# Cross-attention and quantised feed-forward: the order ahead of the loop, the clearing of buffers, and which queue sends the maxima's rows

## The chip, the cores and the metric

One core of one Trainium2 chip. The metric is the device time of one execution in microseconds, as the median of several.

## The reference

x has 32 sequences of 64 tokens with 256 features, so 2048 rows; the context has 128 features a token. The layer adds to x a cross-attention of 32 heads with 8 features each, then a feed-forward network in quantised numbers:

```python
q = rope((layernorm(x) @ Wq), pos); k, v = split(ctx @ Wkv); k = rope(k, pos)
x = x + softmax(q k^T / sqrt(8)) v @ Wout + bout          # per sequence of 64 tokens, per head
h = relu(quant(layernorm(x), s1) @ quant(W1) + b1q)        # 4 bits, weight scale = max|W| / 7
x = x + quant(h, s2) @ quant(W2) + b2q
```

`rope` rotates pairs of features by angles that come from two positions of each token. The result has the shape of x, float32.

## The kernel before

The 2048 rows are 16 tiles of 128 tokens (two sequences each). Two stages matter here.

**Ahead of the loop** four wide blocks `n` of 512 tokens are worked off. TensorE makes the trigonometric tables (`tables`), transposes the normalised x (`x_transposes`), and projects keys, queries and values (`project_k`, `project_q`, `v_round`). VectorE multiplies by the tables (`products(n, w)`, w = 1 keys, 0 queries), GpSimd adds or subtracts the products (`rotate`), ScalarE rounds to float16 (`high_part`), and GpSimd or VectorE forms the rest (`q_low`, `k_low`). Both parts go to a scratch in HBM (`store_keys`, `store_queries`) in a layout that reads back with the head's features along the partitions. Beside this VectorE finds the maximum of each weight matrix (`weight_max`); TensorE transposes the maxima of the rows (`weight_max_rows`), VectorE reduces them (`weight_row_max`) and forms scales (`scales`). ScalarE scales the raw weights (`weight_scaled`). The raw weights lie in `raw`, which is the same memory as half 1 of the queries' array `qk[:, 1, 0]`. That array must be zero where a head group has no rows, so SyncE copies zeros around the shares by DMA: `zero_around(0)` early, `zero_around(1)` once the weights are scaled.

**The loop** has 16 phases `p`, one per tile, and is software-pipelined. In a step TensorE runs `max_logits` (a first look at the logits from the leading halves alone, for the maxima) for the newest phase, transposes the maxima of the phase before (`max_transpose`), computes `logits` of the phase two behind, `attend` three behind and `out_project` four behind. VectorE reduces the maxima (`reduces`, L934). ScalarE copies the row of maxima to `mrow` (`max_copy`, L610), and it goes by an 8 KB DMA into row 96 of the queries' array (`max_row`, L342), so that the next `logits` subtract it. ScalarE forms the exponents (L672) and their float16 parts (L685), GpSimd the rest of them (`low_part`, L510).

Each engine runs its instructions in the order written. All DMAs of the loop are issued by SyncE, also in a written order (`loads(it)`, with `extras(p)` for the stores of blocks 2 and 3), and SyncE stands still where a `wait_ge` is not yet met. A chunk `c` has 256 tokens, so two phases; its loads are `load_max_k`, `load_max_q`, `load_main_k` (three issues each) and `load_main_q` (six). The `logits` of phase p wait for the main loads of its chunk and for its row of maxima. Odd and even phases use the two halves of `mrow` and the semaphores `m_row[1]` and `m_row[0]`. `weights(step)` places small pieces of VectorE work in the loop: the biases' scaling in steps 1 to 3 (`weights(1)` stands ahead of the loop), the last low parts in step 2, the rounding of the weights in steps 4 to 7.

## Time and profile before

| | |
|---|---|
| runs of the kernel, median (lowest to highest) | 226.36 us (224.5 to 227.07) |
| the profiled execution, its time | 227.78 us |
| the profiled execution, its span | 226.0 us |
| mean granted TensorE clock, share of full | 0.879 |
| busy: TensorE, VectorE, ScalarE, GpSimd | 172.9, 164.1, 155.4, 143.8 us |
| moved by DMA | 33.88 MB |

The span runs from the first to the last instruction of the core. In a timeline each line is a run of like instructions on one engine; the bracket tells how long the engine idled ahead of it and what ended that. L numbers are lines of the kernel before. SPq and ACTq are the DMA issues of SyncE and ScalarE.

### The profile page before, as it was taken

The numbers are of one execution on the slowest core, as the hardware profiler recorded it, in microseconds if no ns is written. First come the engines' busy times: TensorE is split into PE (matmuls) and PEld (weight loads), VectorE is DVE, ScalarE is ACT, GpSimd is POOL, SyncE is SP. The second block draws the span as 40 slices with busy tenths as digits, with TensorE's granted clock in tenths as the row PEclk, the third lists the DMA queues.
The fourth block names the chain that finished last, engine by engine and source line by source line (L and its number), as shares of the span: only waits on it lengthen the run. The fifth ranks groups of instructions, "written<-read, shape, count | busy, mean of one in ns | idle before, by whom it ended". The sixth has DMA issues, their size and how long they took to land.

```text
span 226.0 us, 5524 instructions
## 1 busy us (share of the span) xinstructions
PE 172.9 (77%) x2077; PEld 116.6 (52%) x2082; DVE 164.1 (73%) x350; ACT 155.4 (69%) x262; POOL 143.8 (64%) x139
## 2 busy tenths in 40 slices
PE   0589898099735571999979769997988859799983
PEld 0264265046315451776657556675766725466663
DVE  2864999847996991578978736888975856859542
ACT  5957887514746832668869846887899986787850
POOL 5280757946193973558887845889988799075100
PEclk9999999669985555569999958999996988999999
DMA  6999996699808988944998997467460000011214
GB/s 145 313 397 335 238 226 200 132 174 321 144 0 232 216 146 178 222 77 100 188 223 203 201 200 162 102 163 130 127 118 7 1 0 3 0 46 49 93 46 139
DMA packets 32221, 33.88 MB, mean 150 GB/s; under 512 B 6348, under 2 KB 29028, under 8 KB 31972
## 3 DMA queue, kind: packets, MB, share of 16 engines
q1 hardware_dynamic: 31872, 33.33, 63.3%
q8 instruction: 16, 0.26, 0.6%
q10 hardware_dynamic: 324, 0.22, 0.3%
q14 instruction: 9, 0.07, 0.2%
HBM read 18.99 MB, written 8.39 MB: 121 GB/s over the span
## 4 chain that ended last, share of the span: by engine, by line
PE 26%; POOL 22%; DVE 19%; issue 16%; ACT 13%; ACTq 1%; DMA 1%; SPq 1%; POOLq 0%; DVEq 0%
POOL prod_or_out L510 9%; POOL proj_or_probs L510 7%; DVE prod_or_out L899 5%; PE ps L1384 5%; PE ps L1372 3%; PE ps L1302 3%; PE ps L1279 2%; ACT ctx_or_p L672 2%; PE ps L1166 2%; DVE nmax L934 2%; POOL x_sb L516 2%; PE ps L1256 2%; DVE v_all L826 2%; PE ps L1138 2%; ACT trig_or_ffn L730 2%
## 5 line engine op out<-in xcount | busy, mean ns | idle before, releaser
L672 ACT ACTIVATE ctx_or_p<-ps 128x512 f32<-128x512 f32 x64 | 37.4, 585 | 25.9 <-PE ps L1256 25.8
L934 DVE TENSOR_REDUCE nmax<-ps 128x8 f32<-128x512 f32 x64 | 42.2, 686 | 17.2 <-PE ps L1195 16.8
L510 POOL TENSOR_TENSOR proj_or_probs<-ctx_or_p,proj_or_probs 128x512 f16<-128x512 f32 x32 | 38.6, 1221 | 21.7 <-ACT proj_or_probs L685 21.7
L510 POOL TENSOR_TENSOR prod_or_out<-ctx_or_p,prod_or_out 128x512 f16<-128x512 f32 x32 | 37.0, 1175 | 5.7 <-ACT prod_or_out L685 5.7
L1256 PE MATMUL ps<-qk,k_st 97*64 97x192 f16 (+2 forms) x416 | 29.8, 264 | 13.2 <-issue 5.1
L1195 PE MATMUL ps<-qk,q_st 96*64 96x192 f16 (+2 forms) x416 | 29.5, 260 | 7.8 <-DVE nmax L934 7.6
L463 POOL TENSOR_TENSOR rot_or_w<-prod_or_out 128x512 f32<-128x512 f32 x16 | 21.0, 1333 | 20.1 <-DVE prod_or_out L899 20.1
L730 ACT ACTIVATE trig_or_ffn<-ps,b1u,sc 128x512 bf16<-128x512 f32 x32 | 23.0, 779 | 7.1 <-PE ps L1372 7.1
L1256 PEld LDWEIGHTS ps<-qk,k_st 97*64 97x64 f16 x416 | 17.2, 123 | 19.2 <-issue 12.0
L1195 PEld LDWEIGHTS ps<-qk,q_st 96*64 96x64 f16 x416 | 18.5, 125 | 16.1 <-issue 8.5
L899 DVE TENSOR_TENSOR prod_or_out<-ps,trig_or_ffn 128x512 f32<-128x512 f32 x32 | 19.8, 682 | 5.7 <-ACT trig_or_ffn L627 2.8
L1302 PE MATMUL ps<-wo,o_buf 128*128 128x256 f32 x64 | 21.5, 466 | 2.0 <-ACT o_buf L693 2.0
L685 ACT ACTIVATE proj_or_probs<-ctx_or_p 128x512 f16<-128x512 f32 x32 | 20.2, 630 | 1.0
L685 ACT ACTIVATE prod_or_out<-ctx_or_p 128x512 f16<-128x512 f32 x32 | 20.2, 630 | 1.0
L1384 PE MATMUL ps<-rot_or_w,trig_or_ffn 128*128 128x256 bf16 x128 | 16.1, 273 | 2.8 <-DVE trig_or_ffn L1068 2.8
L1166 PE MATMUL ps<-proj_or_probs,proj_w_or_b 128*128 128x512 f32 x32 | 16.8, 662 | 0.0
L1384 PEld LDWEIGHTS ps<-rot_or_w,trig_or_ffn 128*128 128x128 bf16 x128 | 12.2, 98 | 7.8 <-DVE trig_or_ffn L1068 4.5
L1302 PEld LDWEIGHTS ps<-wo,o_buf 128*128 128x128 f32 x64 | 12.7, 219 | 6.3 <-ACT o_buf L693 2.5
L1157 PE MATMUL ps<-ctx_or_p,proj_w_or_b 128*128 128x512 f32 x16 | 9.5, 726 | 8.3 <-DMA proj_w_or_b<-in_wk 8.3
L1068 DVE TENSOR_SCALAR trig_or_ffn<-trig_or_ffn 128x1024 bf16<-128x1024 bf16 x16 | 9.0, 566 | 9.1 <-ACT trig_or_ffn L730 9.1
L1279 PE MATMUL ps<-xln_or_v,proj_or_probs 128*128 128x36 f16 x384 | 12.7, 182 | 3.1 <-POOL proj_or_probs L510 3.1
L539 POOL TENSOR_TENSOR x_sb<-x_sb,proj_w_or_b 128x256 f32<-128x256 f32 x16 | 12.7, 822 | 3.7 <-DVE qk L1048 3.7
(128 smaller groups left out, 326.8 us busy)
## 6 DMA issues: line engine op xcount, KB each, us to landing
k_scr<-hl_or_h SPq DMA_DIRECT2D x12, 256.0 KB, 3.9
k_st<-k_scr SPq DMA_DIRECT2D x16, 176.0 KB, 3.9
qk<-q_scr SPq DMA_DIRECT2D x32, 88.0 KB, 4.5
xln_or_v<-v_all SPq DMA_DIRECT2D x16, 144.0 KB, 3.1
qk<-in_w SPq DMA_DIRECT2D x4, 512.0 KB, 10.3
out_y<-prod_or_out SPq DMA_DIRECT2D x8, 256.0 KB, 2.1
x_sb<-in_x SPq DMA_DIRECT2D x1, 1536.0 KB, 9.2
qk<-qk SPq DMA_DIRECT2D x1, 1536.0 KB, 13.8
```

What stands on the lines that cost most here:

```text
L463: nc.gpsimd.tensor_tensor(rot[w][:, h * WIDE:(h + 1) * WIDE], prod[:, 2 * h, :], prod[:, 2 * h + 1, :], op).then_inc(rot_half, 1)
L510: nc.gpsimd.tensor_tensor(p_lo[ph % 2][:, cols], p32[:, g, :], p_hi[ph % 2][:, cols], ALU.subtract).then_inc(plo_ok, 1)
L672: nc.scalar.activation(p32[:, g, :], ps[:, 2 + g % 2, :], ACT.Exp, scale=SM_SCALE).then_inc(exp_ok, 1)
L685: nc.scalar.activation(p_hi[ph % 2][:, 512 * g:512 * g + 512], p32[:, g, :], ACT.Copy).then_inc(phi_ok, 1)
L730: nc.scalar.activation(hq[n % 2][:, f, :], ps[:, 1 + (FT * n + f) % H_BANKS, :], ACT.Identity, scale=UA[:, 0:1], bias=b1u[:, f:f + 1]).the ...
L899: ins = V.tensor_tensor(prod[:, 2 * h + eo, :], ps[:, 2 + 2 * w + eo, :], cs[:, trg, n * WIDE:(n + 1) * WIDE], ALU.mult)
L934: V.tensor_reduce(nmax[:, ph % 2, HG * g:HG * g + HG], ps[:, g % 2, :].rearrange("p (h k) -> p h k", k=SEQ), AX.X, ALU.max, negate=True).t ...
L1166: ins = T.matmul(ps[:, 2 + eo, :], wq[:, k, eo * P:(eo + 1) * P], xT[:, n, k, :], start=(k == 0), stop=(k == KD - 1))
L1195: ins = T.matmul(ps[64 * s:64 * s + 64, g % 2, cols], q_st[b][0:KROWS, tr, c:c + SEQ], qk[0:KROWS, b, 1, heads, c:c + SEQ], start=True, st ...
L1256: ins = T.matmul(ps[64 * s:64 * s + 64, 2 + g % 2, cols], k_st[b][0:KROWS + 1, tr, c:c + SEQ], qk[0:KROWS + 1, b, 0, heads, c:c + SEQ], st ...
L1302: ins = T.matmul(ps[:, 7, 0:DIM], oT[:, e, :, :].rearrange("p s q -> p (s q)"), wo[:, e, :], start=(e == 0), stop=(e == 1))
L1384: ins = T.matmul(out, hq[n % 2][:, f, i * P:(i + 1) * P], w2q[:, f, :], start=(f == 0), stop=(f == FT - 1))
```

## The change

- TensorE: the trig transposes and `tables(0)` come ahead of `v_round(0)`; `x_transposes(0)` stands behind the trig transposes and writes other banks; `weight_max_rows` stands behind `project_q(2, 1)`.
- VectorE: it, not ScalarE, copies the transposed x of block 0; the last four `row_stats` stand behind the first products; `scales` and `products(2, 0)` change places; `k_low(3)` stands ahead of the loop; the biases are scaled in steps 3, 8 and 9.
- GpSimd: the memset of `xln_or_v` stands ahead of the last key rotation; six memsets (`clear`) zero the raw weights' memory part by part, each behind the scaling of that part.
- SyncE: no `zero_around(1)`; `load_main_q(1, 1)` waits for the memsets and stands ahead of the loop; the stores of block 3 are in steps 3 to 5 (before: 5 to 7); it sends only the odd phases' rows.
- ScalarE: it sends the even phases' rows, right behind their copy.

```diff
@@ SyncE
             def max_row(it, j):
                 sp.wait_ge(m_sb, 4 * it + j + 1)
-                sp.dma_start(max_row_of(j), mrow[:, j % 2, :]).then_inc(m_row[j % 2], 16)
+                if j % 2:
+                    sp.dma_start(max_row_of(j), mrow[:, j % 2, :]).then_inc(m_row[j % 2], 16)
...
-                if p in (5, 6):
-                    store_keys(3, p - 5)
-                if p == 7:
+                if p in (3, 4):
+                    store_keys(3, p - 3)
+                if p == 5:
                     store_queries(3)
...
                         load_max_k(chunk + 2, 0)
+                    extras(p)
                     max_row(it, 1)
...
-                if it == 0:
-                    sp.wait_ge(ld_zero, ZEROED + 16 * 4)
-                    load_main_q(1, 1)
...
             max_row(0, 1)
-            for ok in ws_ok:
-                sp.wait_ge(ok, 3)
-            zero_around(1)
             sp.wait_ge(keys_ok[1], KEY_STORES)
             sp.wait_ge(queries_ok[1], QUERY_STORES)
             sp.wait_ge(s_ps, 2 * GROUPS)
             load_max_k(2, 0)
             load_max_q(2, 0)
+            sp.wait_ge(zeros_ok, 8)
+            load_main_q(1, 1)
@@ GpSimd
+            def clear(i, first, last):
+                pool.wait_ge(ws_ok[i], 1 + max(first - 1, 0))
+                part = raw[:, i, :, :].rearrange("p h n -> p (h n)")[:, first * WIDE:last * WIDE]
+                pool.memset(part, 0.0).then_inc(zeros_ok, 1)
             for n in range(NWIDE):
+                if n == NWIDE - 1:
+                    pool.wait_ge(xT_ps, KD * NWIDE)
+                    pool.memset(xln_or_v[:, 0:WT * DIM], 0.0).then_inc(v_clear, 1)
+                    for i in range(2):
+                        clear(i, 0, 2)
                 rotate(n, 1)
...
                 if n == NWIDE - 1:
-                    pool.wait_ge(xT_ps, KD * NWIDE)
-                    pool.memset(xln_or_v[:, 0:WT * DIM], 0.0).then_inc(v_clear, 1)
+                    for i in range(2):
+                        clear(i, 2, 3)
                 rotate(n, 0)
...
             pool.wait_ge(rot_half, 4 * NWIDE)
+            for i in range(2):
+                clear(i, 3, 4)
@@ ScalarE
                 nc.scalar.activation(mrow[:, ph % 2, :], ps[0:HEADS, 7, DIM:DIM + P], ACT.Copy).then_inc(m_sb, 1)
+                if ph % 2 == 0:
+                    act.wait_ge(m_sb, p + 1)
+                    act.dma_start(max_row_of(ph), mrow[:, 0, :]).then_inc(m_row[0], 16)
...
             norm1(0)
-            xT_copy(0)
             act.wait_ge(trigT_ps, 1)
@@ VectorE
             for i in range(2 * WT, 3 * WT):
                 row_stats(i)
+            for k in range(KD):
+                dve.wait_ge(xT_ps, k + 1)
+                V.tensor_copy(xT[:, 0, k, :], ps[:, KD + k, :]).then_inc(xT_sb, 1)
             mean_over_deviation(1, WT, 2 * WT)
-            for i in range(3 * WT, TILES):
-                row_stats(i)
...
             products(0, 1)
+            for i in range(3 * WT, TILES):
+                row_stats(i)
...
             weight_row_max()
+            products(2, 0)
             scales()
-            products(2, 0)
             k_low(2)
...
             by_head(0, 1)
+            k_low(NWIDE - 1)
...
                 if step == 2:
-                    k_low(NWIDE - 1)
                     q_low(NWIDE - 1)
-                if 1 <= step < 4:
-                    biases(step - 1)
+                if step in BIAS_STEPS:
+                    biases(BIAS_STEPS.index(step))
...
-            weights(1)
             for it in range(TAIL):
@@ TensorE
             project_k(0)
-            pe.wait_ge(ld_id, 32)
-            x_transposes(0)
             pe.wait_ge(trig_ok, 2)
             pe.wait_ge(consts_ok, 4)
             for i in range(TILES):
-                ins = T.transpose(ps[0:24, 2 + i // 8, :].bitcast(bf16)[:, (i % 8) * P:(i % 8 + 1) * P],
+                ins = T.transpose(ps[0:24, i // 8, :].bitcast(bf16)[:, (i % 8) * P:(i % 8 + 1) * P],
                                   trig3[:, i, :], ident16[:, :])
             ins.then_inc(trigT_ps, 1)
+            pe.wait_ge(ld_id, 32)
+            x_transposes(0)
+            pe.wait_ge(trigT_sb, 1)
+            tables(0)
             pe.wait_ge(ld_wv, 16)
             v_round(0)
-            pe.wait_ge(trigT_sb, 1)
-            pe.wait_ge(xT_sb, KD)
-            tables(0)
...
-                if n == 2:
-                    pe.wait_ge(xT_sb, KD * 3)
-                    weight_max_rows()
                 project_q(n, 0)
...
                 project_q(n, 1)
+                if n == 2:
+                    pe.wait_ge(xT_sb, KD * 3)
+                    weight_max_rows()
```

## Rows read from the trace of the kernel before

**Rows 1.** The page: busy time (part 1), and granted clock in tenths (part 2).
```profile
PE 172.9 (77%) x2077; PEld 116.6 (52%) x2082; DVE 164.1 (73%) x350; ACT 155.4 (69%) x262; POOL 143.8 (64%) x139
...
PEclk9999999669985555569999958999996988999999
```

**Rows 2.** Timeline of the head: start us, us, engine, line, operation, idle before.
```profile
12.87 1.94 PE L1150 MATMUL ps<-ident,xln_or_v 128*128 128x128 f32 x8 [0.79 <-ACT xln_or_v L591]
...
16.66 1.87 ACT L621 ACTIVATE hl_or_h<-ps 24x2048 bf16<-24x2048 bf16 x1 [1.22 <-PE ps L1207]
...
20.74 2.48 DVE L899 TENSOR_TENSOR prod_or_out<-ps,trig_or_ffn 128x512 f32<-128x512 f32 x4 [2.84 <-ACT trig_or_ffn L627]
```

**Rows 3.** Timeline from 45 to 66 us.
```profile
45.01 0.48 PE L1183 MATMUL ps<-ident,wmaxp 128*128 128x128 f32 x1 [6.30 <-DVE wmaxp L850]
...
46.13 1.73 DVE L864 TENSOR_SCALAR sc<-wmaxa 128x2 f32<-128x2 f32 x1
...
50.64 2.48 DVE L899 TENSOR_TENSOR prod_or_out<-ps,trig_or_ffn 128x512 f32<-128x512 f32 x4 [2.52 <-PE ps L1166]
...
61.09 2.49 POOL L463 TENSOR_TENSOR rot_or_w<-prod_or_out 128x512 f32<-128x512 f32 x2 [5.53 <-DVE prod_or_out L899]
...
65.73 0.96 POOL L495 MEMSET xln_or_v<- 128x1024 f32 x1
```

**Rows 4.** Timeline: first logits matmuls of phases 0 to 5, 6, 8 and 9.
```profile
70.43 0.64 PE L1256 MATMUL ps<-qk,k_st 97*64 97x192 f16 x6 [2.75 <-DMA qk<-mrow]
...
76.11 0.64 PE L1256 MATMUL ps<-qk,k_st 97*64 97x192 f16 x6
...
90.30 0.64 PE L1256 MATMUL ps<-qk,k_st 97*64 97x192 f16 x6 [4.62 <-DMA qk<-q_scr]
...
98.78 0.64 PE L1256 MATMUL ps<-qk,k_st 97*64 97x192 f16 x6
...
104.47 0.41 PE L1256 MATMUL ps<-qk,k_st 97*64 97x192 f16 x6
...
110.29 0.41 PE L1256 MATMUL ps<-qk,k_st 97*64 97x192 f16 x6
...
117.77 0.41 PE L1256 MATMUL ps<-qk,k_st 97*64 97x192 f16 x6 [1.60 <-issue]
...
132.18 0.64 PE L1256 MATMUL ps<-qk,k_st 97*64 97x192 f16 x6 [3.31 <-issue]
...
139.53 0.41 PE L1256 MATMUL ps<-qk,k_st 97*64 97x192 f16 x6
```

**Rows 5.** SyncE's queue: timeline rows, then the loads' issues (min/median/max ns).
```profile
72.45 3.83 SPq L271 DMA_DIRECT2D qk<-qk  x4
...
82.22 3.89 SPq L329 DMA_DIRECT2D qk<-q_scr  x6
...
126.85 0.55 SPq L342 DMA_DIRECT2D qk<-mrow  x1
...
L329 SPq DMA_DIRECT2D qk<-q_scr x48: 303/421/1685, 44.6 to 163.8; - x48
```

**Rows 6.** Issue to landing: the 16 rows of L342, then DMAs of q_scr.
```profile
DMA to landing us min/median/max: 1.8/3.2/5.2
...
DMA to landing us min/median/max: 2.3/4.4/6.0
```

**Rows 7.** Timeline of ScalarE (issue, copy, gap) and of GpSimd.
```profile
1.20 0.87 ACTq L563 DMA_DIRECT2D prod_or_out<-in_sel  x1
...
123.49 0.25 ACT L610 ACTIVATE mrow<-ps 32x128 f16<-32x128 f32 x1
...
109.36 0.60 ACT L672 ACTIVATE ctx_or_p<-ps 128x512 f32<-128x512 f32 x1 [0.70 <-PE ps L1256]
...
77.00 2.13 POOL L510 TENSOR_TENSOR proj_or_probs<-ctx_or_p,proj_or_probs 128x512 f16<-128x512 f32 x1
...
116.51 1.15 POOL L510 TENSOR_TENSOR prod_or_out<-ctx_or_p,prod_or_out 128x512 f16<-128x512 f32 x1 [0.62 <-ACT prod_or_out L685]
```

More of the change, by code:

```diff
@@ L221, in _build @@
     ZEROED = 16 * 5
+    BIAS_STEPS = (3, 8, 9)
     PARTS2 = ((0, 2 * WT), (2 * WT, 3 * WT), (3 * WT, TILES))
@@ L265, in _, with zero_around @@
                              ).then_inc(ld_misc, 16)
-            def zero_around(array):
+            def zero_around():
                 for j in range(3):
@@ L270, in zero_around @@
                         if heads.stop > heads.start:
-                            sp.dma_start(qk[ROWS * j:ROWS * j + ROWS, array, 0, heads, :].rearrange("r h t -> r (h t)"),
+                            sp.dma_start(qk[ROWS * j:ROWS * j + ROWS, 0, 0, heads, :].rearrange("r h t -> r (h t)"),
                                          qk[ROWS * j:ROWS * j + ROWS, 0, 1, heads, :].rearrange("r h t -> r (h t)")
@@ L275, in _ @@
             sp.wait_ge(zeros_ok, 2)
-            zero_around(0)
+            zero_around()
             sp.dma_start(qk[0:KROWS, 1, 1, :, :].rearrange("r h t -> r (h t)"),
@@ L581, in xT_copy @@
                     act.wait_ge(xT_ps, KD * n + k + 1)
+                    act.wait_ge(xT_sb, KD)
                     nc.scalar.activation(xT[:, n, k, :], ps[:, k, :], ACT.Copy).then_inc(xT_sb, 1)
@@ L618, in _ @@
             norm1(0)
-            xT_copy(0)
             act.wait_ge(trigT_ps, 1)
-            nc.scalar.activation(trigT[:, :], ps[0:24, 2:4, :].bitcast(bf16).rearrange("p b n -> p (b n)"),
+            nc.scalar.activation(trigT[:, :], ps[0:24, 0:2, :].bitcast(bf16).rearrange("p b n -> p (b n)"),
                                  ACT.Copy).then_inc(trigT_sb, 1)
@@ L1143, in x_transposes @@
                 pe.wait_ge(xln_ok, n + 1)
-                if n:
+                if n > 1:
                     pe.wait_ge(xT_sb, KD * n)
@@ L1149, in x_transposes @@
                     for i in range(WT):
-                        ins = T.transpose(ps[:, k, i * P:(i + 1) * P], xln[:, i, k * P:(k + 1) * P], ident[:, :])
+                        ins = T.transpose(ps[:, k + (0 if n else KD), i * P:(i + 1) * P], xln[:, i, k * P:(k + 1) * P], ident[:, :])
                     ins.then_inc(xT_ps, 1)
```

## The prediction

> **What bounds the kernel.** I read the page first. No engine fills the span: TensorE has 77%, VectorE 73%, ScalarE 69%, GpSimd 64% [rows 1]. So the time sits in waits, and the order of the instructions decides. I then read the chain of work that ended last, in order of time, and the timeline along it. Three places stand out.
>
> (a) Head. The first rotary products start on VectorE at 20.74 after 2.84 us of idleness that ScalarE's table copy ends; the copy stands behind a 1.87 us copy of the transposed trig table at 16.66 [rows 2]. From 20.74 to about 39 VectorE has hardly a gap.
>
> (b) Middle. TensorE stands still for 6.30 us until 45.01, at the transpose of the weights' row maxima; `project_q(2, ·)` is written behind it. VectorE then waits 2.52 us for that projection and begins `products(2, 0)` at 50.64, and GpSimd waits 5.53 us before the next rotation at 61.09 [rows 3].
>
> (c) Steps. I take the first logits matmul (L1256) of each phase as a step's mark. Undisturbed, a step takes 110.29 − 104.47 = 5.8 us [rows 4]. From phase 1 to 2 it takes 14.2 (8.4 too much), 2 to 3 8.5 (2.7), 8 to 9 7.35 (1.5); ahead of phase 6 TensorE idles 1.60, ahead of phase 8 3.31 [rows 4]. The two of 2.7 and 1.5 have no idle gap of their own: they follow a long stall, and the granted clock stands at about half, 1.2 of 2.4 GHz, in those slices [rows 1].
>
> What ends the big gaps is SyncE's queue. Phase 2 waits for `load_main_q(1, 1)`, six issues that start at 82.22 and take 3.89; the last landed about 4.2 us later (90.30 − 86.11). Ahead of it in the queue stand four `zero_around(1)` issues of 3.83 in all and the loads of the next maxima [rows 4, 5]. Phase 8 waits for its maximum's row: sent at 126.85, the slowest of the 16 with 5.2 us to landing, so 132.05, and the logits start at 132.18 [rows 4 to 6]. ScalarE had copied the row at 123.49 [rows 7]; for 3 us it stood behind loads and stores. Phase 6 is the same pattern with 1.6 us idle [rows 4].
>
> **The change part by part.**
>
> *Head.* The trig transposes move ahead of the transposes of x and into other banks, and the latter's copy goes from ScalarE to VectorE. The trig transposes now stand behind 1.94 us of x transposes and their wait of 0.79 [rows 2]; without them the trig copy starts 2.7 earlier, about 14.0 in place of 16.66, and so do the tables. VectorE pays two 128x512 copies from PSUM; its nearest row is a product of 2.48/4 = 0.62, so 1.25 [rows 2]. Net 1.4; with the copies at half or double that, 2.1 or 0.2. The four `row_stats` that now stand behind the first products are only moved. I take 1.2 at VectorE's end of the head.
>
> *Middle.* `weight_max_rows` goes behind `project_q(2, 1)`. That projection now waits only for `products(1, 0)`, so it can run in the 6.30 us hole and be done by about 43. `products(2, 0)` then follows the weights' maximum on VectorE directly, and `scales` (it takes from 46.1 until VectorE falls idle at 50.64 − 2.52 = 48.1, so 2.0, of which 1.73 for one instruction) stands behind it. In place of 50.64, products begin at 46.1, 4.5 earlier, and with the head's 1.2 up to 5.7. `scales` is a delay for `k_low(2)`, which has VectorE busy until then anyhow. I take 5.5 for the first exponents; bounds: 3 (if only the hole's 2.52 is saved) and 6.5.
>
> *Memsets and zeroing.* Four DMAs (3.83 us of queue, 1 MB) are replaced by six GpSimd memsets. The row is 0.96 for 128x1024 [rows 3]; so two of 0.96 and four of about 0.5, 3.9 in all. The first two and the memset of `xln_or_v` run ahead of `rotate(3, 1)`, in the 5.53 us hole [rows 3]; they need ScalarE's first weight scaling and, on the shifted clock, end near 53.4 while the rotation is wanted at 55.5. The middle two take the place of the 0.96 memset ahead of `rotate(3, 0)`: no change. The last two lie in the wait for the first probabilities. Cost 0; without that cover 1 to 2 us. A GpSimd operation beside VectorE's low parts took 2.13 in place of 1.15 [rows 7]; at that ratio the middle pair costs 1 us more, which I keep as a bound. The Trainium skill (GPSIMD Engine Reference, Specifications) says that GpSimd's SBUF interface contends with VectorE instructions with two SBUF inputs; by it the pair would be late by that 1 us, and the 2.13 agrees with it.
>
> The moved memset also frees SyncE: `load_v(0, 0)` no longer waits for the memset at 65.73 [rows 3], and SyncE issues it near 55.6; the row of phase 0 goes from ScalarE near 57; the four key stores follow it, all before the second maximum's row exists (about 64.7). So they no longer lie in the queue where the rows are wanted.
>
> *Phase 2.* Behind the row of phase 1 stand now only `load_max_k(2)`, `load_max_q(2)` (three issues of 0.42 each, 1.3) and `load_main_q(1, 1)` (six, 2.5 to 3.89) [rows 5]. They issue from 65.5 to about 71 and land near 75. The logits of phase 1 come at 76.11 − 5.5 = 70.6 [rows 4], so those of phase 2 are wanted at 70.6 + 5.8 = 76.4. So the whole 8.4 goes; bounds 6 and 8.4. `k_low(3)` moves into an idle stretch ahead of step 2 and the bias steps to 3, 8 and 9, where VectorE has slack: nothing.
>
> *Rows 6 and 8 and the stores.* Even rows go from ScalarE right behind the copy, about 2.5 us ahead of where SyncE had them. The last six stores move two steps forward. Row 8 then lands by 5.2 after its sending, about when it is wanted. That gives back 1.6 + 3.3, and the slow step behind them, 1.5: 6.4. But the next thing late is the main load itself: row 5 or 7 on SyncE (0.6), two loads of 1.3, 2.5 for `load_main_q`, and its landing, which took 4.4 in the middle and 6.0 at most [rows 6]: 10 to 12 from the copy, against 2 × 5.8 less about 0.5. So I charge 1.0 at phase 6, where stores are near, and 0.4 at phase 8. Bounds for this item: 0 and 6.4. The step of 2.7 after phase 2 stays, since TensorE is as idle ahead of it as before (bound: another 2.7 gained).
>
> A row sent from another engine's queue might also land sooner than 5.2. The Trainium skill (DMA: Bandwidth & Descriptors, Queues, rings and completion order) has each DMA engine take turns between the queues; by it row 8 would land near the 1.8 of a quiet moment, and the 0.4 at phase 8 would not be due. No row of before can show this.
>
> *ScalarE's price.* Each even row costs a wait for the copy to finish (0.25) and an issue; the nearest rows are ScalarE's own issues of 0.87 and less and SyncE's 0.55 [rows 5, 7]. I take 0.55, so about 0.75 later for the exponents behind it. ScalarE idles 0.70 ahead of the last exponent of each step and GpSimd 0.62 ahead of its last low part [rows 7]; this hides all but 0.1 in five steps, 0.5 in all. In the last steps ScalarE has no gap, so row 14 costs its whole 0.75. Row 0 and 2 are covered by waits. Sum 1.3; bounds 0.5 and, at 0.87 + 0.25 with nothing hidden in six rows, 6.7.
>
> **Sum.** 5.5 + 8.4 + 6.4 − 1.4 − 1.3 = 17.6 us off. The profiled execution ran 227.78 with a span of 226.0; the median of the runs is 226.36. 226.36 − 17.6 = 208.8, so 209.
>
> **Rivals.**
> 1. The queue stays the bound (24%): odd rows and main loads on SyncE still come late at phases 5 to 9, and the 6.4 is not had. For it: steady traffic, landings up to 5.2 [rows 6]. Against: stores are ahead, and SyncE has four issues less. 5.5 + 8.4 − 1.3 = 12.6, so 214.
> 2. The head gives little (10%): `products(2, 0)` is held by something else, for instance `rotate(2, 1)` or the load of the maxima, and only 1.2 arrives: 17.6 − 4.3 = 13.3, so 213.
> 3. Slower (3%): ScalarE's issues stretch when traffic is dense, as one of SyncE's loads did to 1.69 [rows 5], and further for want of room in its queue, with the exponents behind each. It decides from (17.6 + 1.3) / 7 = 2.7 us per even row; at 3.2 it gives 230. Against it: the row's issue at 126.85, amid stores, took 0.55 [rows 5].
> 4. No change (4%): both 1 and 2, and each even row costs 1.5 us: 1.2 + 8.4 − 7 × 1.5 = −0.9, so 227.
> The forecast itself has 59%, with 205 to 213 as its own range.
>
> Range: 204.5 to 217; the low end has the 2.7 too and a cheaper ScalarE, the high end is rival 1 with 3 us of ScalarE on it. About 1% is what a measurement of this kernel can tell from no change. Faster 0.93, same 0.04, slower 0.03.
>
> **What would show it.** Tables near 17 and first products near 18; `products(2, 0)` near 46 or sooner with no TensorE gap of 6 us; first exponents near 65.5; phase 2's logits within 6 us of phase 1's; phases 6 and 8 without gaps over 1 us; ScalarE's exponents behind an even row 0.7 later than behind an odd one. I am wrong if phase 2 waits for `load_main_q(1, 1)` or for the maxima's loads, if an odd row comes late, or if GpSimd's memsets wait for ScalarE's scaling while a rotation stands behind them.

## The result, and the profile after

The changed kernel takes 217.61 us (median, 216.37 to 220.33) where the kernel before, run on the same chip, takes 226.72. The ratio is 0.961 with a 95% interval of 0.9555 to 0.9665: 3.9% faster. The forecast was 209.0 with a range of 204.5 to 217, so the direction was right and about half of the 17.6 us came, 9.1. The profiled execution took 217.08 us with a span of 215.3, which is 10.7 less than before. Some executions are about 1.5% or more slower than the fastest of the same kernel: the ratios leave them out, which leaves `row10_sync` and `rows_all_sync` one execution each (210.86 and 209.79 us) and no interval, and the profiled executions of the kernel before, of these two, of `stores_late` and of `half_and_late` are such slower ones.

The page after: busy time, then the granted clock in 40 slices.

```profile
PE 168.8 (78%) x2077; PEld 113.4 (53%) x2082; DVE 167.5 (78%) x352; ACT 154.6 (72%) x260; POOL 148.2 (69%) x145
...
PEclk9999999999855579999997698579999999999999
```

Against [rows 1] no engine's work changed much, so what was gained or lost is in waits and in the clock. The head and the middle, from the timeline after (start us, us, engine, line, operation, idle before):

```profile
16.46 1.27 DVE L942 COPY proj_or_probs<-ps 128x512 f32<-128x512 f32 x2
...
17.72 2.48 DVE L914 TENSOR_TENSOR prod_or_out<-ps,trig_or_ffn 128x512 f32<-128x512 f32 x4
...
42.23 0.32 PE L1199 MATMUL ps<-ident,wmaxp 128*128 128x128 f32 x1 [1.48 <-DVE wmaxp L865]
...
43.00 2.48 DVE L914 TENSOR_TENSOR prod_or_out<-ps,trig_or_ffn 128x512 f32<-128x512 f32 x4
...
58.63 0.99 POOL L489 MEMSET qk<- 128x512 f32 x2
...
59.59 3.47 POOL L462 TENSOR_TENSOR rot_or_w<-prod_or_out 128x512 f32<-128x512 f32 x2
...
60.04 1.89 DVE L855 TENSOR_TENSOR hl_or_h<-rot_or_w,hl_or_h 128x1024 f16<-128x1024 f32 x1
...
64.21 0.57 ACT L687 ACTIVATE ctx_or_p<-ps 128x512 f32<-128x512 f32 x1
```

The trig copy starts at 13.62 and the first products at 17.72, 3.0 earlier than in [rows 2]. The tables are there at 17.05; what the products still wait for is VectorE itself, whose two copies of x, 1.27, end at 17.73. The row maxima are transposed at 42.23 behind `project_q(2, ·)`, and `products(2, 0)` follow at 43.00, 7.6 earlier than in [rows 3]. The wide memsets lie ahead of the rotation at 53.99; GpSimd still idles 2.78 there and waits for VectorE's products, not for them. The middle pair (58.63) stands right ahead of the last rotation, and the last pair (63.11, 0.99) right ahead of the first low part. The first exponents come at 64.21, 6.9 earlier.

The steps, by the first logits matmul of phases 0, 1, 2, 3, 8, 9, 10 and 11 (same columns):

```profile
60.92 0.64 PE L1271 MATMUL ps<-qk,k_st 97*64 97x192 f16 x6
...
70.17 0.64 PE L1271 MATMUL ps<-qk,k_st 97*64 97x192 f16 x6
...
76.93 0.64 PE L1271 MATMUL ps<-qk,k_st 97*64 97x192 f16 x6
...
82.67 0.41 PE L1271 MATMUL ps<-qk,k_st 97*64 97x192 f16 x6
...
115.44 0.50 PE L1271 MATMUL ps<-qk,k_st 97*64 97x192 f16 x6 [2.39 <-DMA qk<-q_scr]
...
123.45 0.41 PE L1271 MATMUL ps<-qk,k_st 97*64 97x192 f16 x6
...
129.36 0.41 PE L1271 MATMUL ps<-qk,k_st 97*64 97x192 f16 x6
...
140.47 0.64 PE L1271 MATMUL ps<-qk,k_st 97*64 97x192 f16 x6
```

Set against [rows 4] (phases 3, 10, 11 and 15 of before are at 98.78, 145.34, 151.16 and 176.98; phase 15 after is at 167.12):

| stretch | before, us | after, us | gained | forecast |
|---|---|---|---|---|
| start to phase 1 | 76.11 | 70.17 | 5.9 | 5.5 |
| phase 1 to 2 | 14.2 | 6.8 | 7.4 | 8.4 |
| phase 2 to 3 | 8.5 | 5.7 | 2.7 | 0 (a bound: 2.7) |
| phase 3 to 10 | 46.6 | 46.7 | −0.1 | 5.0 |
| phase 10 to 11 | 5.8 | 11.1 | −5.3 | 0 |
| phase 11 to 15 and the end | 74.8 | 74.8 | 0 | about −1.3, the rows' price, in all steps |

The gain forecast ahead of phase 1 came, and most of that at phase 2. Two things are missing: the loop's gain at phases 6 to 9, and 5.3 us in a new hole after phase 10. This is the hole, in the timeline after:

```profile
124.13 0.54 ACTq L626 DMA_DIRECT2D qk<-mrow  x1
...
126.11 4.68 POOL L522 TENSOR_TENSOR prod_or_out<-ctx_or_p,prod_or_out 128x512 f16<-128x512 f32 x4 [0.51 <-ACT prod_or_out L700]
...
128.82 0.77 DVE L807 TENSOR_TENSOR mv<-bnst 128x8 f32<-128x8 f32 x1
...
129.79 1.02 DVE L816 TENSOR_TENSOR mv<-mv 128x8 f32<-128x8 f32 x1
...
130.75 0.72 POOL L528 TENSOR_TENSOR x_sb<-x_sb,bout 128x256 f32 x1
130.81 0.69 DVE L818 TENSOR_SCALAR ve<-ve 128x8 f32<-128x8 f32 x1
...
131.44 2.26 POOL L522 TENSOR_TENSOR proj_or_probs<-ctx_or_p,proj_or_probs 128x512 f16<-128x512 f32 x2
131.54 1.07 DVE L824 SCALAR_TENSOR_TENSOR ve<-mv,ve 128x8 f32<-128x8 f32 x1
...
133.26 0.64 PE L1211 MATMUL ps<-qk,q_st 96*64 96x128 f16 x6 [3.04 <-DVE nmax L949]
```

ScalarE sends row 10 at 124.13 for 0.54. GpSimd's low parts then run from 126.11 for 4.68 without a gap, up to the sum at 130.75. VectorE comes to the variance of the second norm at 128.82, in the middle of this. Seven instructions on 128x8 in a row take until 132.61, 3.8 us (three that take 0.16 are left out). Four of them are long, and each ends where an instruction of GpSimd ends: 129.59 (the third of four ends at 126.11 + 3/4 of 4.68 = 129.62), 130.81 (the end of the stream; 126.11 + 4.68 = 130.79), 131.50 (130.75 + 0.72 = 131.47) and 132.61 (131.44 + half of 2.26 = 132.57). Behind the variance stand the reductions of the maxima that free the banks of `max_logits`, so TensorE idles 3.04 until 133.26. Before, the same seven instructions ran for the most part in GpSimd's gap, from 145.12 to 145.75. From the timeline before:

```profile
144.99 0.17 DVE L792 TENSOR_TENSOR mv<-bnst 128x8 f32<-128x8 f32 x1
...
145.72 0.17 DVE L809 SCALAR_TENSOR_TENSOR ve<-mv,ve 128x8 f32<-128x8 f32 x1
145.75 1.16 POOL L510 TENSOR_TENSOR prod_or_out<-ctx_or_p,prod_or_out 128x512 f16<-128x512 f32 x1 [0.63 <-ACT prod_or_out L685]
```

They took 0.9 us in all, 0.16 to 0.17 each, and GpSimd's last low part followed at 145.75 after its gap of 0.63. The same collision stands elsewhere in the trace before, at two instructions of the biases. This is one of them, beside GpSimd's first four low parts:

```profile
72.68 6.45 POOL L510 TENSOR_TENSOR proj_or_probs<-ctx_or_p,proj_or_probs 128x512 f16<-128x512 f32 x4 [3.55 <-ACT proj_or_probs L685]
...
78.05 1.12 DVE L876 TENSOR_SCALAR b1i<-b1i 128x8 f32<-128x8 f32 x1
```

It ends at 79.17, GpSimd's stream at 79.13; in the changed kernel the same instruction takes 0.29. The view by stretches, after (the first line names the columns; PEclk is the mean granted clock):

```profile
core 0: us, PE busy (x) PEld busy (x) DVE busy (x) ACT busy (x) POOL busy (x), PEclk, DMA share, GB/s
...
132.00:138.00 6.00, 4.74 (x47) 3.09 (x48) 4.21 (x9) 1.44 (x3) 2.85 (x3) 0.56 0.98 191
138.00:141.00 3.00, 3.00 (x49) 2.22 (x50) 1.84 (x4) 1.70 (x4) 0.55 (x1) 0.50 0.46 60
```

After the hole TensorE runs at half clock, 1.2 of 2.4 GHz, up to about 143 (0.53 from 142 to 143, then 1.00). So a wait of 3.0 becomes a step of 11.1 in place of 5.8.

Last, the rows on ScalarE's queue, issue (min/median/max ns) and landing:

```profile
L626 ACTq DMA_DIRECT2D qk<-mrow x8: 510/533/608, 54.5 to 155.4; - x8
...
DMA to landing us min/median/max: 1.8/4.3/5.7
```

### The profile page after: what moved, and what is told of

Its sections match the earlier page's. It is cut to its first block, busy times and chain, and to the rows that moved or that the text cites. A ratio compares the mean times of both kernels' runs of the same rounds, so it can differ in the third digit from the quotient of the medians.

```text
span 215.3 us, 5529 instructions
## 1 busy us (share of the span) xinstructions
PE 168.8 (78%) x2077; PEld 113.4 (53%) x2082; DVE 167.5 (78%) x352; ACT 154.6 (72%) x260; POOL 148.2 (69%) x145
## 4 chain that ended last, share of the span: by engine, by line
DVE 26%; POOL 22%; PE 19%; issue 15%; ACT 9%; DMA 4%; SPq 1%; ACTq 1%; POOLq 0%; DVEq 0%
POOL proj_or_probs L522 8%; POOL prod_or_out L522 7%; DVE prod_or_out L914 7%; PE ps L1399 6%; DMA x_sb<-in_x 4%; POOL rot_or_w L462 3%; PE ps L1387 3%; ACT ctx_or_p L687 3%; PE ps L1317 3%; PE ps L1294 3%; DVE nmax L949 2%; DVE bnst L800 2%; DVE v_all L841 2%; DVE wmax L861 2%; POOL x_sb L528 2%
## 5 line engine op out<-in xcount | busy, mean ns | idle before, releaser
L949 DVE TENSOR_REDUCE nmax<-ps 128x8 f32<-128x512 f32 x64 | 42.2, 686 | 11.4 <-PE ps L1211 10.7
L522 POOL TENSOR_TENSOR proj_or_probs<-ctx_or_p,proj_or_probs 128x512 f16<-128x512 f32 x32 | 37.8, 1195 | 16.8 <-ACT proj_or_probs L700 15.2
L522 POOL TENSOR_TENSOR prod_or_out<-ctx_or_p,prod_or_out 128x512 f16<-128x512 f32 x32 | 38.1, 1203 | 5.4 <-ACT prod_or_out L700 5.3
L1211 PE MATMUL ps<-qk,q_st 96*64 96x192 f16 (+2 forms) x416 | 29.9, 264 | 11.1 <-DVE nmax L949 7.7
L1211 PEld LDWEIGHTS ps<-qk,q_st 96*64 96x64 f16 x416 | 18.6, 127 | 19.7 <-DVE nmax L949 10.3
L1317 PE MATMUL ps<-wo,o_buf 128*128 128x256 f32 x64 | 19.9, 437 | 2.0 <-ACT o_buf L708 2.0
L1182 PE MATMUL ps<-proj_or_probs,proj_w_or_b 128*128 128x512 f32 x32 | 15.2, 607 | 0.1
L1317 PEld LDWEIGHTS ps<-wo,o_buf 128*128 128x128 f32 x64 | 11.9, 206 | 6.0 <-ACT o_buf L708 2.5
```

Of the source, the lines that this page charges most:

```text
L522: nc.gpsimd.tensor_tensor(p_lo[ph % 2][:, cols], p32[:, g, :], p_hi[ph % 2][:, cols], ALU.subtract).then_inc(plo_ok, 1)
L949: V.tensor_reduce(nmax[:, ph % 2, HG * g:HG * g + HG], ps[:, g % 2, :].rearrange("p (h k) -> p h k", k=SEQ), AX.X, ALU.max, negate=True).t ...
L1211: ins = T.matmul(ps[64 * s:64 * s + 64, g % 2, cols], q_st[b][0:KROWS, tr, c:c + SEQ], qk[0:KROWS, b, 1, heads, c:c + SEQ], start=True, st ...
L1317: ins = T.matmul(ps[:, 7, 0:DIM], oT[:, e, :, :].rearrange("p s q -> p (s q)"), wo[:, e, :], start=(e == 0), stop=(e == 1))
```

## The experiments

Each is the changed kernel with one edit, except where it says otherwise. A ratio is against the kernel before, measured beside it. Phase marks are those of each profiled execution. `half_main_k` has two executions only, hence its wide interval.

| kernel | median us (lowest to highest) | ratio (95%) |
|---|---|---|
| the change | 217.61 (216.37–220.33) | 0.961 (0.9555–0.9665) |
| row10_sync | 214.92 (210.86–216.16) | none |
| rows_all_sync | 213.86 (209.79–216.01) | none |
| late_rows_sync | 211.82 (210.68–212.59) | 0.9424 (0.9353–0.9494) |
| before_act_rows | 226.62 (225.99–229.05) | 1.013 (1.0005–1.0254) |
| bias_even | 218.45 (216.7–219.5) | 0.9636 (0.9557–0.9716) |
| rows_and_bias | 210.55 (209.66–214.2) | 0.9288 (0.9235–0.9341) |
| stores_late | 219.12 (216.53–220.85) | 0.9625 (0.9527–0.9723) |
| half_main_k | 216.27 (215.22–217.31) | 0.9633 (0.9491–0.9775) |
| half_and_late | 207.94 (206.98–210.23) | 0.9149 (0.9107–0.9192) |
| zero_by_dma | 221.38 (220.11–225.81) | 0.9777 (0.9683–0.9871) |
| maxima_first | 221.59 (219.66–224.03) | 0.9743 (0.9649–0.9837) |
| klow_back | 218.78 (216.45–219.8) | 0.976 (0.9666–0.9854) |

**The hole after phase 10.** The theory: ScalarE's wait and issue shift GpSimd's stream against VectorE's small instructions. First row 10 alone goes back to SyncE.

```diff
-                if ph % 2 == 0:
+                if ph % 2 == 0 and p != 10:          # ScalarE
-                if j % 2:
+                if j % 2 or 4 * it + j == 10:        # SyncE
```

> The changed kernel, but the row of phase 10 alone is sent by SyncE again. Theory A (GpSimd collision): ScalarE's issue in step 10 to 11 delays GpSimd's low parts, so that they run without a gap just when VectorE does the seven small instructions of the second norm's variance, each of which then waits for a GpSimd instruction to end (3.8 us in place of 0.9, and a half clock behind it). Then this kernel has the variance in under 1.2 us, phase 10 to 11 takes about 6 us in place of 11.1, and the time falls from 217.6 to about 212.5. Theory B (the stretch at 128 to 133 has another cause, such as where the stores or the steps themselves now stand): no change, 217 to 218.

The timeline of this kernel around its step 11:

```profile
128.52 3.40 POOL L522 TENSOR_TENSOR prod_or_out<-ctx_or_p,prod_or_out 128x512 f16<-128x512 f32 x3
...
131.78 0.17 DVE L807 TENSOR_TENSOR mv<-bnst 128x8 f32<-128x8 f32 x1
...
132.50 0.17 DVE L824 SCALAR_TENSOR_TENSOR ve<-mv,ve 128x8 f32<-128x8 f32 x1
132.53 1.16 POOL L522 TENSOR_TENSOR prod_or_out<-ctx_or_p,prod_or_out 128x512 f16<-128x512 f32 x1 [0.62 <-ACT prod_or_out L700]
```

GpSimd's stream is one instruction shorter and has its gap, the variance takes 0.9 again, and the step from phase 10 to 11 takes 5.8 (126.40 to 132.13 is the one before; 132.13 to 137.95 this one). That one 8 KB send decides 5.3 us of the step here. The median of 214.92 is above the 212.5 expected, with one execution at 210.86; the kernel before took 227.57 beside it. All four times lie below the lowest of the change, 216.37.

All rows by SyncE:

```diff
-                if ph % 2 == 0:
+                if False:                            # ScalarE
-                if j % 2:
+                if True:                             # SyncE
```

> The changed kernel with all 16 rows sent by SyncE. Theory A: step 11 is clean (saves about 5 us), row 14 costs ScalarE nothing (0.7), but rows 4, 6 and 8 stand behind the loads and come 1 to 3 us late each: about 214 to 219. Theory C (the rows on ScalarE's queue are what makes the change fast): over 221. Where the main loads are what limits phases 5 to 8, rows from SyncE cost little and the time is near 213.

Both groups of small instructions are short again: the variance runs in a gap, 10 to 11 takes 5.8, and `biases` of step 9 take 0.28, 0.28 and 0.17. 213.86 is what was expected where rows from SyncE cost little; over 221, the theory that ScalarE's sends make the change fast, did not come. TensorE now idles 2.30 ahead of phase 0, for its row, and 2.85 ahead of phase 4, so the early rows look worth sending from ScalarE. Hence rows 10, 12 and 14 by SyncE and the others by ScalarE:

```diff
-                if ph % 2 == 0:
+                if ph % 2 == 0 and p <= 8:           # ScalarE
-                if j % 2:
+                if j % 2 or 4 * it + j > 8:          # SyncE
```

> The changed kernel, but the even rows of phases 10, 12 and 14 are sent by SyncE, which is hardly loaded by then; rows 0 to 8 stay on ScalarE. Theory A: step 11 is clean (5 us less) and the last steps win back the 0.7 to 1.4 that rows 12 and 14 cost ScalarE: 211 to 213, level with or below the kernel with all rows on SyncE. Rival: ScalarE's rows are no gain anywhere, then it stays above that kernel's 213.9.

211.82; its interval lies apart from that of the change, so sending rows 10, 12 and 14 from ScalarE costs about 2% of the time. That the early rows gain anything on ScalarE is not shown: rows_all_sync, without any, has times from 209.79 to 216.01, on both sides of this kernel's 210.68 to 212.59. The opposite test gives the kernel before this one part of the change, the even rows from ScalarE:

```diff
@@ kernel before, SyncE
+                if j % 2:
                     sp.dma_start(max_row_of(j), mrow[:, j % 2, :]).then_inc(m_row[j % 2], 16)
@@ kernel before, ScalarE, behind the copy to mrow
+                if ph % 2 == 0:
+                    act.wait_ge(m_sb, p + 1)
+                    act.dma_start(max_row_of(ph), mrow[:, 0, :]).then_inc(m_row[0], 16)
```

> The kernel before with this one part of the change alone: even rows from ScalarE right behind the copy. My prediction's account: phases 6 and 8 lose their gaps of 1.6 and 3.3 us and 1.3 is paid, so about 222. Theory A: GpSimd's stream is late by half a microsecond in step 11 here too, the variance collides with it, and the 4 to 5 us come back: 226 to 228, no gain.

There is no gain, as theory A had it: the ratio is 1.013, its interval just above 1. The idle time ahead of phase 6 is gone and that ahead of phase 8 falls from 3.31 to 1.99, as the change meant, and the step from phase 10 to 11 takes 10.3. VectorE's timeline of this kernel:

```profile
138.63 0.76 DVE L796 TENSOR_TENSOR mv<-bnst 128x8 f32<-128x8 f32 x1
...
141.33 1.07 DVE L813 SCALAR_TENSOR_TENSOR ve<-mv,ve 128x8 f32<-128x8 f32 x1
```

With 1.02 and 0.70 between them these are the same durations at the same four of seven instructions, in a kernel that shares nothing else with the change. So no other part of the change is needed for it.

The sends are not always enough, however. Of the eight kernels here in which ScalarE sends row 10, seven have the hole (steps of 10.0 to 11.1). The eighth, maxima_first (its edit is shown below), sends the row too and has none:

```profile
131.15 0.54 ACTq L626 DMA_DIRECT2D qk<-mrow  x1
...
133.12 3.44 POOL L522 TENSOR_TENSOR prod_or_out<-ctx_or_p,prod_or_out 128x512 f16<-128x512 f32 x3 [0.57 <-ACT prod_or_out L700]
...
136.65 0.17 DVE L807 TENSOR_TENSOR mv<-bnst 128x8 f32<-128x8 f32 x1
...
137.40 1.17 POOL L522 TENSOR_TENSOR prod_or_out<-ctx_or_p,prod_or_out 128x512 f16<-128x512 f32 x1 [0.83 <-ACT prod_or_out L700]
```

The row goes 5.8 ahead of phase 10's logits (136.99) in place of 5.2, GpSimd keeps a gap of 0.83, the variance takes 0.9, and the step to phase 11 takes 5.8. So what costs the time is the missing gap; whether a send closes it depends on how the engines stand to each other there.

**The biases in step 9.** In the changed kernel two of them, `L894` and `L896`, take 1.13 and 1.00 at 112.07 and 113.44, beside a GpSimd stream of 4.68 from 109.73. (They lie between the logits of phase 7, at 106.70, and of phase 8.) Step 10 in place of 9:

```diff
-BIAS_STEPS = (3, 8, 9)
+BIAS_STEPS = (3, 8, 10)
```

> The changed kernel with the last third of the biases in step 10 in place of 9, and nothing else. Theory A: 1 to 2 us faster than the changed kernel, 215.5 to 216.5, with the collision in step 11 still there. Rival: no difference from 217.6.

The instructions fall to 0.21, 0.28 and 0.17, but the 1 to 2 us expected did not come: the median, 218.45, cannot be told from 217.61, and the hole after phase 10 stays, a step of 10.0. The step from phase 8 to 9 falls from 8.0 to 6.5, but the biases are not shown to be the cause: klow_back has them in step 9, as long as before (1.14 and 1.00), and takes 6.5 too; rows_all_sync has them short there and takes 7.9. What differs is how long the clock stays at half behind phase 8. This edit together with the one of late_rows_sync:

> The changed kernel with rows 10, 12 and 14 sent by SyncE (as in the kernel with late rows on SyncE) and the last third of the biases in step 10 in place of 9. Theory A: behind an even row from ScalarE the small VectorE work at the end of the next odd step collides with GpSimd's unbroken stream (L894 1.13 and L896 1.00 in step 9 where rows come from SyncE 0.28 and 0.17). Step 10 has GpSimd's gap again, so both are short and phase 8 to 9 takes 6 to 7 us in place of 8: 209.5 to 211. Rival: the slow step 8 to 9 is only the half clock behind the gap ahead of phase 8; then 211.8 stays.

The timeline of this kernel, in steps 10 and 11:

```profile
122.24 0.22 DVE L894 TENSOR_SCALAR b1i<-b1i,sc 128x8 f32<-128x8 f32 x1
...
128.19 0.17 DVE L807 TENSOR_TENSOR mv<-bnst 128x8 f32<-128x8 f32 x1
...
128.94 1.17 POOL L522 TENSOR_TENSOR prod_or_out<-ctx_or_p,prod_or_out 128x512 f16<-128x512 f32 x1 [0.61 <-ACT prod_or_out L700]
```

All of them are short. Of the versions that compute everything this has the lowest median: 210.55, ratio 0.9288, apart from the change's 0.961. Against late_rows_sync it gains 1.3 in the median, and the intervals, from two comparisons, only just miss each other. Two steps got shorter, 8 to 9 from 8.5 to 6.5 and 10 to 11 from 6.8 to 5.8, and the clock came back sooner. The rival named, the half clock behind phase 8, is not ruled out as the cause.

**Phase 8.** TensorE idles 2.39 ahead of it, and what ends that is a DMA of `load_main_q`. Is it the stores, or the traffic? The stores of block 3 back in steps 5 to 7, as before:

```diff
-                if p in (3, 4):
-                    store_keys(3, p - 3)
-                if p == 5:
+                if p in (5, 6):
+                    store_keys(3, p - 5)
+                if p == 7:
                     store_queries(3)
```

> The changed kernel with the last six stores in steps 5 to 7 as before. My theory: the stores come into SyncE's queue later, ahead of the main loads of phases 6 and 8, and cost 1 to 2 us: 219. Rival: SyncE issues the same number of DMAs in the same stretch, so their place changes under 0.5 us.

The gap at phase 8 stays, 2.29, and the time cannot be told from that of the change. The stores are neither the cause nor the cure. Then the traffic: `load_main_k` and `load_max_q` read half of their columns for chunks 2 and up, so the output isn't the reference's.

```diff
             for row, heads, cols in shares():       # load_main_k; load_max_q likewise
+                n = heads.stop - heads.start
+                if chunk > 1:
+                    n = n // 2
-                sp.dma_start(k_st[b][row:row + ROWS, 0:heads.stop - heads.start, :].rearrange("r h t -> r (h t)"),
-                             chunk_of(1, chunk)[:, cols]).then_inc(ld_main[b], 16)
+                sp.dma_start(k_st[b][row:row + ROWS, 0:n, :].rearrange("r h t -> r (h t)"),
+                             chunk_of(1, chunk)[:, cols.start:cols.start + n * CHUNK]).then_inc(ld_main[b], 16)
```

> The changed kernel with half the columns left out of load_main_k and load_max_q for chunks 2 and up (the output is wrong for it): the same number of DMA issues in the same order, some 20% fewer bytes. Theory D (the 16 DMA engines are the limit in phases 4 to 8): issues and landings shorten, the gap ahead of phase 8 (2.4) goes, and the time falls by 2 to 5 us. Theory E (SyncE's issue time is the limit, 0.42 to 0.55 us for each of some 40 DMAs per two chunks): the gap stays at 2 us or more.

TensorE's timeline of this kernel, phase 8 (phase 7 is at 107.10) and the wait behind it:

```profile
113.36 0.41 PE L1277 MATMUL ps<-qk,k_st 97*64 97x192 f16 x6
...
115.47 0.41 PE L1217 MATMUL ps<-qk,q_st 96*64 96x128 f16 x6 [1.24 <-DVE nmax L955]
```

The DMA engines' share falls from 0.91 and 0.92 (64 to 98 and 98 to 120 us) to 0.66 and 0.62, and the step into phase 8 takes 6.3 without an idle gap; the same number of DMAs is issued. `load_main_q` of phase 8 is issued 0.7 sooner (106.94 in place of 107.67) and phase 8 comes 2.1 sooner, so the bytes in flight, and not SyncE's order alone, make it late. The steps 8 to 9 (8.2) and 10 to 11 (10.7) stay: with a third of the traffic gone the variance still takes 3.8. Traffic is not what stretches VectorE. Behind phase 8 TensorE now waits 1.24 for VectorE's reductions, which stand behind the long bias instructions; so in this kernel they are on the path. The time barely moves, 216.27, where 2 to 5 us less were expected: the hole after phase 10 is as large, and what phase 8 gained is lost later, where the profiled execution has a mean granted clock of 0.80 from 140 to 166 us and the change's 0.98 from 142 to 168. With the hole closed too (rows_and_bias and the half columns; again that part of the loads is left out), so the three edits `BIAS_STEPS = (3, 8, 10)`, rows 10, 12 and 14 by SyncE, and the one just shown:

> The kernel with rows 10 to 14 on SyncE and the last biases in step 10, and again with half the columns left out of load_main_k and load_max_q for chunks 2 and up (so its output is wrong): what the gap ahead of phase 8 is worth where nothing collides behind it. Theory D (landing of the main loads): the gap of 2.6 goes and with it part of the half clock behind it, 207 to 208.5. Rival (the gap is hidden by a later limit, as the 216.3 of the first kernel with half the bytes may mean): 210 to 211.

207.94, 2.6 less than rows_and_bias, and the intervals lie apart. This is about what the late loads at phase 8 still cost there, and it is the size of the step's excess (8.9 against 6.3). With neither late loads nor biases in the way the step from 8 to 9 takes 5.6.

**The parts ahead of the loop.** The second half's zeros by DMA again, in the old place, and no memsets:

```diff
             max_row(0, 1)
+            for ok in ws_ok:
+                sp.wait_ge(ok, 3)
+            zero_around(1)
...
-            sp.wait_ge(zeros_ok, 8)
+            sp.wait_ge(ld_zero, ZEROED + 16 * 4)
             load_main_q(1, 1)
@@ GpSimd
-                    for i in range(2):
-                        clear(i, 0, 2)
...
```

> The changed kernel with SyncE's zero_around(1) in place of GpSimd's six memsets, load_main_q(1, 1) still ahead of the loop. My prediction's account: four issues of 3.8 us stand ahead of the loads of phase 2 again and 1 MB more moves, so phase 2's logits come 4 to 6 us later than 76.9, and the time rises to 221 to 223. Rival (the main loads land late for another reason): under 2 us.

Timeline of this kernel (SPq are SyncE's issues): the last rotation, the first exponents, `load_main_q(1, 1)` and the first logits matmul of phase 2:

```profile
58.77 2.48 POOL L465 TENSOR_TENSOR rot_or_w<-prod_or_out 128x512 f32<-128x512 f32 x2
...
62.58 0.60 ACT L683 ACTIVATE ctx_or_p<-ps 128x512 f32<-128x512 f32 x1
...
73.74 3.52 SPq L330 DMA_DIRECT2D qk<-q_scr  x6
...
79.39 0.64 PE L1267 MATMUL ps<-qk,k_st 97*64 97x192 f16 x6 [0.89 <-DMA qk<-q_scr]
```

Phase 2 waits for `load_main_q(1, 1)`, issued 5.5 later than at 68.26, and the step takes 10.7 in place of 6.8. But phase 2 comes only 2.5 later than 76.93, not 4 to 6, as phase 1 comes 1.5 sooner (68.70 in place of 70.17): without the middle and last memsets the rotation starts at 58.77 in place of 59.59 and takes 2.48 in place of 3.47, and the exponents start 1.6 sooner. So the memsets are worth more than they cost, but they are not free. The time rises by 3.8, and the intervals (from 0.9683, up to 0.9665) do not touch. Not all of the 3.8 need be this wait: the step from phase 2 to 3 has the half clock in this execution, 8.5. The weights' maximum ahead of `project_q(2, 0)` again:

```diff
+                if n == 2:
+                    pe.wait_ge(xT_sb, KD * 3)
+                    weight_max_rows()
                 project_q(n, 0)
...
                 project_q(n, 1)
-                if n == 2:
-                    pe.wait_ge(xT_sb, KD * 3)
-                    weight_max_rows()
```

> The changed kernel with TensorE's transposes of the weight maxima ahead of project_q(2, 0) again. Theory (the head's gain came from this move): the first exponents come 3 to 4.5 us later than 64.2 and the time rises by as much, to 221 or 222. Rival (SyncE's queue sets phase 2 anyhow, since its loads start with the scratch of blocks 0 and 1): phase 2's logits stay at 76.9 and the time is the same.

TensorE and VectorE, timeline of this kernel:

```profile
42.64 0.47 PE L1199 MATMUL ps<-ident,wmaxp 128*128 128x128 f32 x1 [5.23 <-DVE wmaxp L865]
...
49.22 2.48 DVE L914 TENSOR_TENSOR prod_or_out<-ps,trig_or_ffn 128x512 f32<-128x512 f32 x4 [5.57 <-PE ps L1182]
```

The hole on TensorE is back with 5.23, and the first logits come at 66.24 in place of 60.92, 5.3 later (the exponents 5.7, where 3 to 4.5 were expected). The median rises by 4.0; the intervals overlap by 0.0016. The 4.0 is not the price of this move alone, as the profiled execution has no hole after phase 10. `k_low(3)` back in step 2:

```diff
             by_head(0, 1)
-            k_low(NWIDE - 1)
...
                 if step == 2:
+                    k_low(NWIDE - 1)
                     q_low(NWIDE - 1)
```

> The changed kernel with k_low(3) back in step 2. The prediction put this move at nothing. Theory A (the same collision): VectorE's k_low at 60.04 took 1.89 beside the last rotation, which took 3.47 in place of 2.49; put back, the rotation is 1 us shorter and the first exponents come near 63.2, but step 2 is longer by 1 to 2 us of VectorE. Net between 1 us faster and 1 us slower.

This stays unclear: the medians are 1.2 apart and the times overlap. In the changed kernel `k_low(3)` runs beside `rotate(3, 0)`, which takes 3.47 for its two at 59.59, where two of these took 2.49 in [rows 3], and takes 1.89 itself. With it back in step 2, phase 1 comes at 69.41 in place of 70.17, but the time is no better.

## Why the prediction was right and wrong

- **Head: right in sign, too small.** I counted 2.7 less 1.25 for VectorE's two copies. The tables came 3.7 earlier (17.05 against the wait's end at 20.74), and of the copies' 1.27 only 0.7 lies behind that. So 3.0 in place of 1.4 at the first products.
- **Middle: right, with one cost missed.** `products(2, 0)` came 4.6 earlier beyond the head's 3.0; I had 4.5. maxima_first shows 5.3 at the first logits for it alone. To phase 1 the two give 5.9, I had 5.5; part is lost at 59.59, where `rotate(3, 0)` takes 3.47 beside `k_low(3)`, for which I had put nothing (klow_back: 2.49).
- **Memsets: sizes right, cost 0 wrong.** 0.95 each for the wide ones, 0.5 for the others, and the 1 us more that I held as a bound for the middle pair did not come (0.99 for the two). But of the sum's terms the cost of 0 failed: zero_by_dma, without the memsets, has the first exponents 1.6 sooner and phase 1 1.5 sooner. Against the kernel before, the middle pair replaces a memset of 0.96 in the same place, so most of this is a gain missed and not time added.
- **Phase 2: right.** 7.4 of 8.4. In zero_by_dma the step is 3.9 longer again. The last 1.0 is a step of 6.8, not 5.8, with the clock at half.
- **Phase 2 to 3: I kept 2.7, and it went, by chance.** row10_sync is the same code up to there and shows 8.5. The two compared by stretch, after first (columns as in the clock's view above):

```profile
77.00:83.00 6.00, 6.00 (x117) 4.76 (x119) 5.10 (x12) 4.99 (x11) 5.20 (x5) 0.91 0.92 217
```

The same stretch of row10_sync:

```profile
77.00:83.00 6.00, 6.00 (x70) 4.35 (x70) 3.52 (x8) 3.84 (x8) 5.16 (x5) 0.50 0.90 220
```

Both come to 77 at 0.50, with TensorE as busy (6.65 of the 7 us from 70 to 77). In one the clock rises between 77 and 79, in the other it is still 0.50 from 83 to 86. Three more kernels are the same up to there: late_rows_sync 5.9, rows_and_bias 6.1, bias_even 8.2. So the change's profiled execution had one of two outcomes that its code allows. That its span gained 10.7 and the medians 9.1 is mostly another thing: the profiled execution of before stands 1.1 above its median, that of after 0.5 below. A term that depends on the clock's return should have had both values in the sum's range; as it was, 2.7 more gain stood only as a bound.

- **Rows 6 and 8: the step that failed first.** I had 6.4 less 1.4. The row itself was no longer last, but the main load stood right behind it: 2.39 of idle time at phase 8, where I had charged 0.4, and about the same step as before, 8.7 against 8.9. At phase 6 the step gained 1.7, and steps 3 to 5 lost 1.1. I had worked out 10 to 12 us from copy to landing against 11.1 available, and then took the favourable end. SyncE issues without a pause from 73.96 to 120.9, and the DMA engines are 91% busy. In the trace of before this share is 1.01 from 110 to 132 us, and my working had no term for it. Nor did the 1.5 of the slow step behind phase 8 come: it takes 8.0, before 7.35. That is rival 1, in part: the queue stays the bound, and half_main_k shows that its bytes are part of it.
- **Row on ScalarE's queue.** Landing took 1.8/4.3/5.7 us, before 1.8/3.2/5.2 on SyncE's [rows 6]; rows 0 to 8, in traffic, took 3.9 to 5.7, rows 10 to 14 took 1.8. Another queue brought no faster landing in this traffic. The Trainium skill (DMA: Bandwidth & Descriptors, Issuing engines are not separate DMA queues) says that starting DMAs on several engines saves only the sequencer's time; the trace agrees, by these landings. That each engine's turn would bring row 8 in 1.8, the other rule of that page that I had weighed, the trace does not bear out: row 8 took 4.7.
- **ScalarE's price: the step that failed worst.** The direct price was right (wait 0.28, issue 0.54, where I had 0.25 and 0.55) and so was what hides it, GpSimd's gap of 0.62 [rows 7]. But I treated that gap as slack that costs nothing to use up. It was the slot in which VectorE's small instructions run. I had even seen an operation of 1.15 take 2.13 [rows 7] and used it for the memsets only, and the trace of before has the collision itself, in bias instructions of 1.12 at 68.04 and 78.05. Cost: 5.3 after phase 10, where 0.5 stood for five steps together. From both sides this is shown by row10_sync (one send less, no hole) and before_act_rows (the sends alone, the hole); maxima_first shows that it is the gap, not the send as such, that decides. "VectorE has slack: nothing" for the biases was wrong in their durations (1.13 and 1.00 in step 9); what that costs in the change is open, as the late loads of phase 8 cover it, and in half_main_k, where they do not, TensorE waits 1.24 behind it. The Trainium skill (SBUF — State Buffer, SBUF: two separate sides) says that VectorE and GpSimd share one pair of SBUF ports, which one of them holds for a whole instruction while the other blocks; it names VectorE instructions with two SBUF inputs and those in a two-port mode. The trace agrees in that four of the seven end with GpSimd's instructions, `L818` with one SBUF tensor among them. No run here took GpSimd's SBUF inputs away, so that it is this pair of ports is the page's, not shown here.
- **Late rows: not settled.** I charged row 14 its whole 0.75; phases 11 to 15 lost 0.8, and the tail behind them gave 0.8 back. In late_rows_sync phases 11 to 15 take 25.3 in place of 26.7, but rows 12 and 14 both moved there, and no run moves row 14 alone.

In one line: 5.9 + 7.4 + 2.7 − 0.1 − 5.3 = 10.6 of the 10.7 in the span. Set against the forecast's 17.6: 5.1 missing at phases 3 to 10, 5.3 after phase 10 and 1.0 at phase 2, against 2.7 of luck with the clock, 0.4 more up to phase 1, and 1.3 charged for the rows that the other stretches do not show.

## What to carry to other kernels

Before you spend an engine's idle gap, look who else works in it: in GpSimd's gap of 0.6 us seven 0.16 us instructions of VectorE ran at their own speed, and without it the step took 5.3 us more. Look in the trace at hand for short instructions that take several times their usual duration; the kernel before had some. Where a row or a flag is sent sooner, work out the next item in the same chain with the traffic that it meets, by the DMA share of that stretch; it takes the row's place. A slow step that follows a stall at half clock is worth both of its values in a range, as identical code showed 5.7 and 8.5.

## What was unexpected of the hardware

- A chain of seven VectorE instructions on 128x8 takes 0.9 us alone and 3.8 beside an unbroken GpSimd stream of 1.15 us operations; four of seven take 0.69 to 1.07 in place of 0.17. It repeats to 0.02 us in seven kernels.
- An 8 KB DMA issued by ScalarE holds it for 0.53 us, but where it closes GpSimd's gap a step of 5.8 becomes one of 10.0 to 11.1, by way of two other engines.
- A third less DMA traffic (a share of 0.62 in place of 0.92) left these durations as they were.
- The same code left half clock at about 78 us in one execution and after 86 in another: one step of 5.7 or 8.5.
